# GpSimd's low part of a weight piece as three instructions of 256 columns in place of one of 768

### What is the reference?

```python
def attn(x, Wq, Wk, Wv, Wo):             # 16 query heads of 16, one key and value head
    q = (x @ Wq).reshape(B, T, 16, 16).transpose(0, 2, 1, 3)
    k, v = x @ Wk, x @ Wv
    s = einsum('bhqd,bkd->bhqk', q, k) * 16 ** -0.5      # causal mask
    return einsum('bhqk,bkd->bhqd', softmax(s), v) ... @ Wo

def moe(x, gate_w, gate_up, down, similarity):           # 32 experts, d_ff 96, top 8
    p = softmax(x @ gate_w.T); value, index = top_k(p, 8); w = value / sum(value)
    # the last 4 of the 8 are rerouted to the most similar of the first 4,
    # where that similarity is at least 0.5; combine = one_hot(index) weighted by w
    for e in range(32):
        g, u = split(x @ gate_up[e].T, 2)
        y += (silu(g) * u) @ down[e].T * combine[:, e]

x = layernorm(x + attn(x)); x = layernorm(x + moe(x))
```

### Which lines change?

The one subtraction of a piece becomes three over 256 columns each; the semaphore is raised by the last of them. ScalarE's cast, the fetches and VectorE's own low parts are as before.

```diff
+CUTS = 3
...
                     (high, low), _ = cut_place(k)
                     pool.wait_ge(cut_high, k + 1)
-                    nc.gpsimd.tensor_tensor(low, stage[k % NSTAGE][:], high.bitcast(F32), ALU.subtract).then_inc(low_cut["POOL"], 1)
+                    for i in range(CUTS):
+                        part = slice(i * PIECE // CUTS, (i + 1) * PIECE // CUTS)
+                        last = nc.gpsimd.tensor_tensor(low[:, part], stage[k % NSTAGE][:, part], high[:, part].bitcast(F32), ALU.subtract)
+                    last.then_inc(low_cut["POOL"], 1)
```

### What did one profiled run look like?

The page is one execution under the profiler, slowest core; times in us unless marked ns, Lnnn a source line. Parts: engine busy times, 40 slices in busy tenths (PEclk is TensorE's granted clock), DMA queues, the critical chain, the costliest instruction groups (busy, mean ns, idle before and its releaser), DMA issues.

```text
span 230.8 us, 5866 instructions; the slowest of 8 cores (228.1 to 230.8 us)
## 1 busy us (share of the span) xinstructions
PE 210.6 (91%) x1728; PEld 157.2 (68%) x1728; DVE 153.9 (67%) x310; ACT 103.0 (45%) x199; POOL 84.8 (37%) x106
## 2 busy tenths in 40 slices
PE   6998899699978999999999979799999999999980
PEld 4765454465553535768989967578778788999970
DVE  0068989568889696221556981998756456988855
ACT  2163055737855847776224435233332324555310
POOL 0375235426747571000000636928033422335202
PEclk9999999889999999999999999999999999999995
DMA  5399034722314205320000162042200002110002
GB/s 141 107 156 180 12 90 146 197 68 71 87 54 138 72 4 105 98 110 3 3 3 0 22 185 68 1 139 67 71 0 3 3 0 70 20 50 3 0 3 92
DMA packets 8550, 15.26 MB, mean 66 GB/s; under 512 B 2253, under 2 KB 5453, under 8 KB 8520
## 3 DMA queue, kind: packets, MB, share of 16 engines
q1 hardware_dynamic: 6376, 8.44, 13.8%
q0 software_dynamic: 2000, 6.05, 11.3%
q10 hardware_dynamic: 144, 0.38, 0.6%
HBM read 13.53 MB, written 0.52 MB: 61 GB/s over the span
## 4 chain that ended last, share of the span: by engine, by line
PE 74%; DVE 8%; issue 8%; DMA 3%; POOL 2%; ACT 1%; SPq 1%; DVEq 0%; POOLq 0%; ACTq 0%
PE ring L661 21%; PE scored L661 17%; PE ring L542 8%; PE pv L591 6%; PE scored L567 5%; PE misc L517 4%; DMA rankw<-in_rankw 2%; POOL prod L1168 2%; PE misc L630 2%; PE ring L546 1%; PE misc L692 1%; DVE x L922 1%; PE pv L692 1%; DVE mx L886 1%; DMA qs<-mrow 1%
## 5 line engine op out<-in xcount | busy, mean ns | idle before, releaser
L661 PE MATMUL scored<-xr,wg 128*128 128x512 f32 (+1 forms) x264 | 52.9, 349 | 3.5 <-DVE ga L1030 3.5
L886 DVE TENSOR_REDUCE mx<-ring 128x1 f32<-128x512 f32 (+1 forms) x80 | 50.7, 680 | 3.0 <-PE ring L542 1.6
L767 ACT ACTIVATE pr<-scored 128x512 f32<-128x512 f32 x72 | 39.1, 606 | 26.2 <-PE scored L569 11.0
L661 PEld LDWEIGHTS scored<-xr,wg 128*128 128x128 f32 x264 | 41.1, 188 | 11.0 <-issue 5.5
L661 PE MATMUL ring<-wd,hr 128*128 128x256 f32 x288 | 39.6, 295 | 0.0
L661 PEld LDWEIGHTS ring<-wd,hr 128*128 128x128 f32 x288 | 37.3, 190 | 0.8 <-issue 0.2
L1153 POOL TENSOR_TENSOR wg<-stage,wg 128x768 fp32r<-128x768 f32 x16 | 29.1, 1829 | 21.0 <-ACT wg L821 20.9
L542 PE MATMUL ring<-ks,qs 104*128 104x512 bf16 (+1 forms) x96 | 30.8, 351 | 3.7 <-issue 1.5
L813 ACT CAST hr<-hf 128x512 fp32r<-128x512 f32 x24 | 14.8, 620 | 30.8 <-DVE hf L1044 23.5
L807 ACT ACTIVATE th<-scored 128x512 f32<-128x512 f32 (+1 forms) x29 | 14.6, 503 | 29.5 <-PE scored L661 24.1
L1030 DVE SCALAR_TENSOR_TENSOR ga<-th,scored 128x512 f32<-128x512 f32 (+1 forms) x29 | 16.3, 562 | 13.5 <-ACT th L807 13.3
(11 more groups left out here) (168 smaller groups left out, 247.5 us busy)
## 6 DMA issues: line engine op xcount, KB each, us to landing
stage<-in_guT POOLq DMA_DIRECT2D x8, 384.0 KB, 4.0
stage<-in_guT SPq DMA_DIRECT2D x8, 384.0 KB, 4.0
stage<-in_dT SPq DMA_DIRECT2D x5, 384.0 KB, 3.4
stage<-in_dT POOLq DMA_DIRECT2D x3, 384.0 KB, 3.5
xt<-in_xT SPq DMA_DIRECT2D x2, 512.0 KB, 8.1
qs<-qp SPq DMA_DIRECT2D x12, 64.0 KB, 4.8
qs<-qp POOLq DMA_DIRECT2D x12, 64.0 KB, 4.5
sel<-in_sel POOLq DMA_DIRECT2D x1, 576.0 KB, 5.7
```

Source lines behind the costliest of these rows:

```text
L661: last = nc.tensor.matmul(dst, lhs(a, c), rhs(b, c), start=(first and i == 0), stop=(stop and i == len(pairs) - 1))
L767: nc.scalar.activation(pr[x % NPR][:], scored[x % RB][:], ACT.Exp, scale=SCALE).then_inc(exp_done, 1)
L886: nc.vector.tensor_reduce(dst, bank[:, 0:len(unit) * keys].rearrange("p (n k) -> p n k", k=keys), AX.X, ALU.max).then_inc(ring_free, 1)
```

### How fast was the old version?

| what | before |
|---|---|
| median of 3 runs | 233.88 us |
| the profiled execution's own time | 232.46 us |
| span of the slowest core (of 228.1 to 230.8 us) | 230.8 us |
| PE, busy | 210.6 us (91%) |
| DVE (VectorE), busy | 153.9 us (67%) |
| ACT (ScalarE), busy | 103.0 us (45%) |
| POOL (GpSimd), busy | 84.8 us (37%) |
| low parts on GpSimd, wg: x16 | 29.1 us, 1829 ns each |
| low parts on GpSimd, wd: x7 | 13.8 us, 1969 ns each |

### What happened to the run time?

| what | before | after |
|---|---|---|
| median of 6 runs | 233.53 us | 230.03 us |
| range of the runs | 232.87 to 234.19 us | 229.39 to 230.79 us |
| the profiled execution's own time | 232.46 us | 230.79 us |
| span of the slowest core | 230.8 us | 229.1 us |
| spans of all cores | 228.1 to 230.8 us | 224.1 to 229.1 us |

The account below looks back on a forecast made before the run. The prediction took PE, busy for 91% of the span, to wait for VectorE in places. Savings of 2.0 us (x, keep, part of the cast), taken as 1.5, against 0.1 of GpSimd cost, gave 232.5 us, range 231.3 to 233.9.

Parts of the forecast that it names:

- VectorE waits until the GpSimd instruction in flight ends, and gets in between two: At VectorE's waits: GpSimd holds a port for one whole instruction, releasing it between two; a third is some 0.76 us.
- x would save about 1.0 us of wait: At a slot's norm: with thirds x gets in at about 67.4 in place of 68.4, saving about 1.0 us.
- this was all x is worth: At a slot's norm: x, on the chain, was counted at about 1.0 us, for its wait alone.
- The sum: Over norm and routing: x about 1.0, keep about 0.7, cast 0.2 to 0.4; 2.0 us, taken as 1.5.
- the cast feeds products for which PE waits only in part: In the routing: the cast saves about 0.9 us, of which 0.2 to 0.4 counts, as PE waits only in part.
- keep would save 0.7 us as it lies on the chain: In the routing: keep, 16 columns taking 1.53 us, lies on the chain and would save about 0.7 us.
- 0.5 us would be absorbed: Over the whole gain: PE has its own work between, so 2.0 us was taken as 1.5.
- GpSimd's longer pieces would cost 0.1 us: On GpSimd: each piece costs about 0.45 us more, 23 pieces some 10 us; counted as 0.1 us, as it often idles.
- the way to slower: In the routing: GpSimd's products and splits held up, VectorE held up several times a piece; about 234.8 us, chance of slower 0.09.

### Why was the prediction wrong?

The main cause of the 3.5 us is a wait of VectorE for the GpSimd instruction in flight, at two places: at the x of the second slot (the normalised slot that PE transposes), and at the cast and the one-hot of the indices in the routing. Cutting the low parts there shortened the stretch behind that x by 2.19 us and the one behind the cast by 1.52 us at the median core. Behind the first place the TensorE clock falls on some cores, worth 1.1 us on a core that loses it, and that is a part of the 2.19 us. With thirds in the four low parts of these two places alone the kernel took 230.19 us against 234.37 (ratio 0.9837), as much as with all 23 (0.9853); with thirds in the other nineteen alone it took 235.12 us, no faster. The prediction had the mechanism and the direction, and gave 232.5 us with a range down to 231.3; the measured 230.03 us lies outside. Point by point:

- **That VectorE waits until the GpSimd instruction in flight ends, and gets in between two.** Right. The x of the second slot took 1.82 us beside a whole low part, 0.74 us beside thirds, and 0.41 us with the whole low part started after it; that last kernel took 231.58 us against 234.38, with no instruction made smaller. The Trainium skill, in "SBUF — State Buffer", section "Who interferes with whom", says that where a VectorE instruction in a two-port mode meets GpSimd, whoever issues first gets the shared port pair for the whole instruction and the other fully blocks. By that rule a wait ends at an instruction's end, and the trace agrees: the cast of 32 columns ended at 130.80 us, where the first of two low parts gave way at about 130.75. In which mode the instructions that waited ran, no run here shows.
- **That x would save about 1.0 us of wait.** Right in size: the stretch behind it fell from 17.0 to 16.0 us (16.2 on one core) on the cores whose clock stayed up in both kernels.
- **That this was all x is worth.** This is the first step that failed: a term was left out. While x waited, PE was idle for 1.12 us, and behind that gap five of eight cores had a lowered TensorE clock (0.57 of full speed from 68 to 72 us on core 0) and a stretch of 18.0 to 18.6 us. With PE given ten small products in the gap, and x as long as before, all eight cores kept the clock and took 17.2 to 17.3 us; that kernel took 233.08 us against 234.38. In the three kernels where x was long and its gap open (the kernel before, and those with thirds only beside the routing's first steps or only in the nineteen others) the clock from 66 to 76 us was lowered on 19 of 24 cores; in the three where x took 0.74 us (thirds in all 23, in the four, or in the one beside x) on 2 of 24. With the wait of 1.0 us, x is worth 2.2 us at the median core in place of 1.0. The sum also left out the x of the first slot, which fell from 0.93 to 0.53 us; its stretch fell by 0.26 us. The Trainium skill, in "TensorE: Matmul & The Clock Gate", section "What's actually happening", says that how busy PE has been sets its clock, at one of two levels. The traces agree on the levels: 1.00 on full stretches, and 0.50 from 68 to 72 us on core 0 of the kernel with thirds only beside the first routing steps. They agree that PE's activity matters, as filling the gap kept the clock at 1.00 on all eight cores; but the same gap of 1.12 us was followed by the lower level on some cores and not on others.
- **That the cast feeds products for which PE waits only in part, so 0.2 to 0.4 us of its 0.9 count.** This is the second step that failed. VectorE was the one that paced there: from the cast to the scaling of the top weights it has eight instructions in a row, and on core 0 PE stood idle for 0.30 and 1.21 us behind them (0.27 us in all after). All of the cast's gain (1.59 to 0.48 us) came through, and the one-hot of 1024 columns, which the sum left out, fell too (2.01 to 1.61). The stretch fell by 1.52 us, and by the same 1.5 with thirds at this place alone.
- **That keep would save 0.7 us as it lies on the chain.** This is the third step that failed, with the opposite sign. keep did fall from 1.53 to 0.72 us, but the comparison behind it went from 0.21 to 0.83 us and the product behind that from 0.18 to 0.54, each held by the next third; the stretch grew by 0.17 us. Before, one wait at keep lasted to the end of the pair of low parts, and the two behind it ran free; with thirds the three waited one by one to the end of the same pair, which takes 4.21 us in place of 3.65.
- **That 0.5 us would be absorbed and GpSimd's longer pieces would cost 0.1 us.** Of the gains at x, the cast and the one-hot nothing was absorbed: every later stretch up to keep, and behind the coefficients, had the same length to 0.02 us. What was absorbed stood outside the sum: the scaling of the top weights fell from 1.07 to 0.51 us, but VectorE then waited 0.83 us for ScalarE in place of 0.27 (core 0), and the stretch from the scaling to keep stayed at 14.85 us. The longer pieces (42.9 to 52.8 us in all) cost nothing that this kernel shows; with the routing's first steps left as they were they delayed its products by 0.3 us.
- **That longer low parts hold GpSimd's products up, and that VectorE, held up several times a piece, loses in the routing (the way to slower).** Both exist, as the last two points show: 0.3 us at the products with the nineteen other pieces in thirds, 0.17 us at keep. The kernel with those nineteen had a ratio of 1.0037 (0.9999 to 1.0076), which reaches no change. Both are small beside the two gains.

Not settled is how much of the clock's 1.1 us on a core reaches the time of the slowest core. The kernel with the gap filled was at 0.997 (0.9928 to 1.0012), which holds both no change and the whole of it. In the profiled execution of the kernel before, the slowest core was one that kept its clock, so the 1.3 us that the other five lost did not set that time.

### What carries over to other kernels?

An instruction of VectorE far over its own size, which ends with one of GpSimd, is a wait for that whole instruction: look what PE does meanwhile, cut the GpSimd work (or start it later) at the instructions that PE waits for, and leave it whole where VectorE has several small ones in a row, since they then wait one by one (here 0.17 us lost; with all 23 pieces in thirds the ratio was 0.9853 and with the four alone 0.9837, which their intervals don't separate). Count such a wait through the engine that paces the stretch, all of it if that is VectorE itself. And where a wait makes PE idle, look at the granted clock on all cores in the stretch behind it, as the clock may cost as much as the wait.

### What did the hardware show unexpectedly?

- A gap of PE of only 1.12 us (on core 0 in 4 us in which it was busy for 2.17) was followed by a lowered clock on some cores and not on others with about the same gap (five and three of eight before; all eight in the kernel with thirds only beside the first routing steps, gaps of 1.05 to 1.12 us). Closing it with thirds didn't help every core: two of 24 cores still had the lowered clock.
- Ten products of 256 columns that nobody reads, 1.25 us in all, kept the clock up on all eight cores.
- Three VectorE instructions in a row each waited between GpSimd instructions: beside thirds of 0.75 us, keep and the two behind it took 0.72, 0.83 and 0.54 us. Not every one waits: the clip of four columns right behind the cast took 0.16 us while the second low part of the pair had just begun.
- VectorE instructions with an operand in PSUM didn't wait: ga (256 columns) took 0.38 to 0.42 us beside low parts and without. The Trainium skill says the same of instructions with at most one SBUF input outside the two-port modes ("SBUF — State Buffer", "Who interferes with whom"), and the trace agrees for ga. x, keep and the cast have one tensor operand in SBUF each too, and they waited.
